# Five-layer graph network: scan lines from PSUM to SBUF, scans cut into eight pieces, and a second PSUM buffer for the one-hot product

## The edit

`turned` becomes an SBUF tile of the same size. Each scan is issued as eight instructions of 8 features, 8 x 28 = 224 elements each; only the last one counts up the semaphore. `ps_pick`, the PSUM tile of the one-hot product, gets two buffers in place of one, so that TensorE waits for the addition of the chunk before last. Eight one-hot matrices in place of five are made ahead of `add_parts`.

```diff
--- before.py
+++ after.py
@@ -48,6 +48,7 @@
 assert PICKED % PAIR == PICKED_LAST % PAIR == 0
 RING = 10
 MIDDLE = 8
+FEW = 8
 DH = D // 2
 CENTRE = N // 2
 LAYERS = 5
@@ -1046,9 +1047,9 @@
                 with ExitStack() as ctx2:
                     sb, ps = tiles(ctx2, "sage_edges")
                     hots = sb("hots", [NB, RING, source_rows.xt * P], BF16)
-                    ps_pick = ps("ps_pick", [P, 1, source_rows.xt // PAIR, 512])
+                    ps_pick = ps("ps_pick", [P, 2, source_rows.xt // PAIR, 512])
                     got = sb("got", [P, 2, TC, D])
-                    turned = ps("ps_lines", [P, D * W1])
+                    turned = sb("turned", [P, D * W1])
                     mask_max = sb("mask_max", [P, D * W1], BF16)
                     mask_sum = sb("mask_sum", [P, D * W1], BF16)
                     both = sb("both", [P, TC, 2 * D])
@@ -1119,17 +1120,20 @@
                                 out3, out, mask, keeps, joins = ((max3, run_max, mask_max, ALU.min, ALU.max),
                                                                  (sum3, run_sum, mask_sum, ALU.mult, ALU.add))[which]
                                 Chain(dve, schain, c * 2 + which)(v.tensor_copy(in3[:, :, 0:1], out3[:, :, TC:W1]))
-                                v.tensor_tensor_scan(out[:], mask[:], turned[:], 0.0, keeps, joins).then_inc(scanned, 1)
+                                for f0, n in pieces(D, FEW):
+                                    at = slice(f0 * W1, (f0 + n) * W1)
+                                    ins = v.tensor_tensor_scan(out[:, at], mask[:, at], turned[:, at], 0.0, keeps, joins)
+                                ins.then_inc(scanned, 1)
                                 dve.wait_ge(scanned, c * 2 + (which + 1))
 
                             def add_parts(i, k, g):
-                                source_rows.add_parts(dve, nc, ps_pick, got, L * NCH + i, k, g, L, 1)
+                                source_rows.add_parts(dve, nc, ps_pick, got, L * NCH + i, k, g, L, 2)
 
                             def step(i, k, g, g_next):
 
-                                hots_of(i + 1, 1 - k, g_next, 0, 5)
+                                hots_of(i + 1, 1 - k, g_next, 0, 8)
                                 add_parts(i, k, g)
-                                hots_of(i + 1, 1 - k, g_next, 5, 14)
+                                hots_of(i + 1, 1 - k, g_next, 8, 14)
                                 scan(i, k, g, 0)
                                 hots_of(i + 1, 1 - k, g_next, 14, 19)
                                 scan(i, k, g, 1)
@@ -1149,7 +1153,7 @@
                         def _(pe):
                             with pe.Fori(0, NCH // 2) as g:
                                 for k in range(2):
-                                    source_rows.pick(pe, nc, ps_pick, hots, parts, L * NCH + g * 2 + k, k, 1)
+                                    source_rows.pick(pe, nc, ps_pick, hots, parts, L * NCH + g * 2 + k, k, 2)
 
                 with ExitStack() as ctx2:
                     sb, ps = tiles(ctx2, "sage_nodes")
```

## What the kernel has to compute

```python
def sage_conv(x, src, dst, n_nodes, wl, bl, wr):
    xj = x[src]
    deg = segment_sum(ones, dst)
    amax = where(deg > 0, segment_max(xj, dst), 0)
    amean = segment_sum(xj, dst) / maximum(deg, 1.0)
    return concatenate([amax, amean], axis=-1) @ wl.T + bl + x @ wr.T
...
for i in range(5):
    h_res = h
    h = sage_conv(h, src, dst, n, conv_wl[i], conv_bl[i], conv_wr[i])
    h = silu(layer_norm(h, ln_g[i], ln_b[i]) + (x_res if i == 0 else h_res))
```

## The kernel as it stood

| | before |
|---|---|
| median of the timed runs | 7708.3 us |
| the profiled execution: its own time, its span | 7704.84 us, 7703.1 us |
| PE, DVE, ACT, POOL busy over the span | 58%, 65%, 35%, 70% |
| PE, DVE, ACT, POOL busy from 4300 to 4500 us, inside one layer's chunks | 154.65, 158.03, 102.32, 154.60 us of 200 |
| granted TensorE clock from 4300 to 4500 us | 0.88 |
| L1086 ends (used half of `got` free), two chunks in a row | 4315.62 us, 4341.47 us |

### Its profile

How to read it: one execution, slowest core, us unless ns; L and a number is a source line. 1 busy time by engine, 2 the same in 40 slices (tenths; PEclk the granted TensorE clock), 3 DMA queues, 4 the chain that set the end, 5 groups by cost and what they waited for, 6 DMA issues and landing times. The chain is left out here.

```text
span 7703.1 us, 118993 instructions
## 1 busy us (share of the span) xinstructions
PE 4429.5 (58%) x42954; PEld 4184.8 (54%) x42954; DVE 4991.1 (65%) x8224; ACT 2668.2 (35%) x1466; POOL 5425.5 (70%) x4485
## 2 busy tenths in 40 slices
PE   4211111111026777677767777677766777588985
PEld 4211111111026777577666776577766777478884
DVE  7644445544227787687867778687767878566663
ACT  0221112121003555355544555355544545223331
POOL 3588888888705777577766777577766777267773
PEclk9655555555558898799988899798978998677786
DMA  5455444454312333233332333233322333122221
GB/s 240 82 75 72 71 71 70 78 75 73 34 74 72 108 106 102 67 102 107 103 94 78 100 108 100 68 108 100 108 88 80 107 102 108 39 64 76 75 73 33
DMA packets 445054, 672.33 MB, mean 87 GB/s; under 512 B 219617, under 2 KB 324989, under 8 KB 423219
## 3 DMA queue, kind: packets, MB, share of 16 engines
q0 software_dynamic: 241728, 193.11, 16.5%
q10 hardware_dynamic: 25920, 291.97, 9.5%
q1 hardware_dynamic: 177348, 186.60, 8.5%
HBM read 275.02 MB, written 396.14 MB: 87 GB/s over the span
## 5 line engine op out<-in xcount | busy, mean ns | idle before, releaser
L226 POOL DMA_INDIRECT sage_edges_got<-h_rows,all_index x2850 | 2961.5, 1039 | 1258.3 <-issue 1243.4
L259 PE MATMUL sage_edges_ps_pick<-all_parts,sage_edges_hots 125*128 125x192 bf16 x30000 | 2877.0, 263 | 1019.1 <-DVE sage_edges_hots L248 726.8
L259 PEld LDWEIGHTS sage_edges_ps_pick<-all_parts,sage_edges_hots 125*128 125x128 bf16 x30000 | 2739.4, 105 | 1156.6 <-DVE sage_edges_hots L248 792.0
L885 POOL DMA_INDIRECT table<-scatter_sums,scatter_to_row x810 | 1563.8, 1931 | 301.7 <-issue 182.6
L248 DVE TENSOR_SCALAR sage_edges_hots<-all_picked_src,all_node_id 125x1024 bf16<-125x1024 f16 x3750 | 1564.1, 484 | 133.9 <-PE sage_edges_ps_pick L259 79.4
L226 POOL DMA_INDIRECT last_edges_got<-h_rows,all_index x630 | 608.9, 966 | 319.6 <-issue 319.6
L840 PE MATMUL scatter_ps_pick<-all_curv_part,scatter_turned_hot 125*128 125x25 bf16 x2430 | 70.1, 182 | 1276.9 <-DVE scatter_turned_hot L744 1276.9
L840 PEld LDWEIGHTS scatter_ps_pick<-all_curv_part,scatter_turned_hot 125*128 125x128 bf16 x2430 | 67.1, 104 | 1282.5 <-DVE scatter_turned_hot L744 1282.5
L1086 ACT ACTIVATE sage_edges_ps_lines<-sage_edges_got 128x1728 f32<-128x1728 f32 x150 | 472.6, 3151 | 747.2 <-DMA sage_edges_got<-h_rows,all_index 747.2
L1091 ACT ACTIVATE sage_edges_both<-sage_run_max 128x1728 f32<-128x1728 f32 x150 | 487.0, 3246 | 657.7 <-DVE sage_run_max L1122 657.7
L1094 ACT ACTIVATE sage_edges_both<-sage_run_sum 128x1728 f32<-128x1728 f32 x150 | 493.9, 3293 | 448.6 <-DVE sage_run_sum L1122 448.6
(11 more groups left out here) (310 smaller groups left out, 4815.5 us busy)
## 6 DMA issues: line engine op xcount, KB each, us to landing
scan_rows<-sage_edges_both ACTq DMA_DIRECT2D x150, 1728.0 KB
all_picked_src<-by_tile SPq DMA_DIRECT2D x180, 256.0 KB
sage_edges_got<-h_rows,all_index POOLq DMA_INDIRECT x2850
first_rows<-prep_zero SPq DMA_DIRECT2D x30, 877.5 KB
scatter_filled<-first_rows SPq DMA_DIRECT2D x30, 877.5 KB, 6.9
scatter_tile_src<-by_tile SPq DMA_DIRECT2D x30, 864.0 KB, 4.5
scatter_rows<-in_edge SPq DMA_DIRECT2D x30, 864.0 KB, 6.4
sum_rows<-last_edges_both ACTq DMA_DIRECT2D x30, 864.0 KB
```

The costliest lines, as they stand in the source:

```text
L226: pool.indirect_dma_start(got[:, k, i, :], None, rows, bass.IndirectOffsetOnAxis(ap=index[:, k, i:i + 1], axis=0)).then_inc(self.gathered[ ...
L259: ins = nc.tensor.matmul(ps_pick[:, k % buffers, j // PAIR, j % PAIR * 3 * D:(j % PAIR + 1) * 3 * D], hots[:, (k * NA + a) % RING, j * P:( ...
L885: pool.indirect_dma_start(tables[i % NT], bass.IndirectOffsetOnAxis(ap=to_row[:, k, i:i + 1], axis=0), sums[:, k, i, :], None, compute_op= ...
```

## Expected

GpSimd's indirect DMAs were taken to bound the layers' chunks. Waits under the SBUF scans, about 1.9 us a chunk, add 285 us over 150 chunks, with nothing off for the PSUM buffer: 7990 us, between 7840 and 8150.

## Timing with the edit

The edit cost 3.3% of the run time.

| | before | after |
|---|---|---|
| median of the timed runs | 7708.3 us | 7965.95 us (7950.49 to 7969.59) |
| ratio, 95% interval | | 1.0327 [1.0304, 1.035] |
| the profiled execution: its own time, its span | 7704.84, 7703.1 us | 7950.49, 7948.7 us |
| PE, DVE, ACT, POOL busy from 4300 to 4500 us | 154.65, 158.03, 102.32, 154.60 us | 139.50, 154.78, 96.32, 157.64 us |
| granted TensorE clock in that stretch | 0.88 | 0.86 |

A forecast was written before the change was run, and what follows sets the result against it.

The forecast's parts named there:

- GpSimd bounds the chunks, and a wait taken from TensorE is worth next to nothing: Layer chunks: 19 indirect DMAs make 25.5 us of a 25.85 us period; the second PSUM buffer gains next to nothing.
- A scan with its lines in SBUF shuts GpSimd out: Layer scans: with both inputs in SBUF, GpSimd's DMA stands still until the instruction ends, here 0.49 to 0.55 us a piece.
- GpSimd gets in between two of the eight pieces: Layer scans: cut in eight, each holds GpSimd only for one piece, about 0.55 us, not the whole scan.
- A DMA in a scan loses 0.25 to 0.45 us, and 5 to 6 fall into a chunk's scans: Layer scans, 8.8 us a chunk: DMAs falling into them lose about 1.9 us a chunk, 285 us over 150 chunks.
- Nothing else is in the sum: Whole kernel: only the DMAs' loss under the scans, 285 us, is counted; nothing is taken off for the PSUM buffer.
- VectorE's extra time fits into its idle time: Layer chunks: VectorE's own 1 us more a chunk is absorbed, as about a fifth of its period is idle.
- The way to the other side: Layer chunks: gaps nearly free for GpSimd, fewer DMAs meeting one-hot bursts give back 140 us, 7570 us; chance of faster 0.1.

## Looking back

### Why the prediction was right

The forecast was 7990 us, from 7840 to 8150; the kernel takes 7965.95 us, 3.27% more than before with an interval of 3.04 to 3.5%.

The main cause: with the lines in SBUF both inputs of each scan are read from SBUF, and GpSimd's indirect DMAs, which bound the chunks, wait for such an instruction to end. Their 2850 instructions are busy for 245.9 us more, and the span is 245.6 us longer. 218 us of that fall on the 730 DMAs that begin under a scan (1.243 us each, 0.944 us before); the rest, 28 us, is a net shift among DMAs that begin elsewhere. Four changed kernels show the cause. With the second PSUM buffer taken back the kernel takes 7941.3 us, so the loss is not the buffer's. With the scans in eight pieces and the lines left in PSUM it takes 7719.16 us, against 7712.31 us before, so it is not the pieces'. With the lines in SBUF and the scans whole it takes 8763.7 us, and one DMA per scan stands still to the scan's end, 4.43 us where a free one takes 0.94 us. With the mask of the sum scan alone moved to PSUM the kernel with one PSUM buffer falls from 7941.3 to 7851.94 us, and the DMAs under that scan go back from 1.26 to 0.946 us while those under the other stay at 1.22 us.

The steps, one by one:

- *GpSimd bounds the chunks, and a wait taken from TensorE is worth next to nothing.* It held: within a layer nothing but 0.30 us passes between two DMAs, before and after, and two PSUM buffers (7965.95 us) are not faster than one (7941.3 us).
- *A scan with its lines in SBUF shuts GpSimd out, as the scan of the kernel's scatter stage does, which reads SBUF alone.* It held. That stage had a DMA of 5.26 us beside a scan of 3.95 us, where a free one takes 1.57 us; the whole scan in SBUF gave DMAs of 4.43 us beside a scan of 3.89 us. The Trainium skill, page "SBUF — State Buffer", section "Who interferes with whom", says that a VectorE instruction with two SBUF inputs contends with a GpSimd instruction that reads SBUF. For the indirect DMAs the trace agrees: 1.220 us with both inputs in SBUF, 0.946 us with one of them in PSUM.
- *GpSimd gets in between two of the eight pieces.* It held: the DMAs that begin under the pieces average 1.243 us and not over 4 us.
- *A DMA in a scan loses 0.25 to 0.45 us, and 5 to 6 fall into a chunk's scans: 285 us over 150 chunks.* The mechanism was right and the term was somewhat too large: 730 DMAs, 4.9 a chunk, lost 0.30 us each, which is 218 us. The 285 us stood for about 0.35 us at each of 5.5.
- *Nothing else is in the sum.* This missed by a small amount, and in the other direction: the DMAs that begin under one-hot matrices lose 299 us in place of 257 us, for a reason that no run isolates, and the remaining DMAs give back 14 us, so that 218 + 42 - 14 = 246 us. That the forecast of 285 us came nearer to the whole than to its own term is luck: one error was 67 us too much, the other 28 us too little.
- *VectorE's extra time fits into its idle time.* It held: the pieces alone, 4.20 us where a whole scan takes 3.89 us, left the time at 1.0006 of the time before, with an interval of 0.9996 to 1.0016.
- *The way to the other side*, in which GpSimd slips into the gaps nearly free and steadier TensorE work thins out the bursts, did not come: under pieces a DMA pays 0.30 us, and the one-hot matrices cost GpSimd 299 us where they cost 257 us.

### What to carry to other kernels

Where GpSimd's indirect DMAs bound a stage, look at what VectorE runs when each begins: a scan that reads two SBUF inputs held one DMA up to its end here (4.34 us on average), and cutting it into eight pieces made the wait short but left one at every DMA that began under them (1.24 us, where a free one takes 0.94 us). Moving one of the two inputs to PSUM took the wait away, whether it was the lines or, for the sum scan, the mask. PSUM space spent on that was worth 3% here (7719.16 us against 7941.3 us, both with eight pieces and one buffer), while about the same space spent on a second buffer for an engine that waits anyway was worth nothing; so before PSUM is given to another tile, ask what its present use keeps apart.

### What the runs showed of the hardware

- A wait under a whole scan is long but rare. With the scans whole and in SBUF, the DMA that meets one starts 0.1 to 0.4 us after the scan and ends 0.75 to 0.77 us after the scan's end in all 290 cases, where a free one takes 0.944 us in all. So it is held once, about 0.2 us after its start (0.944 - 0.76), an estimate from these numbers: its length is the rest of the scan plus a constant.
- Eight pieces of 224 elements add 0.31 to 0.35 us to a scan of 1792 (4.20 and 4.24 us against 3.89 us); the profile gives each piece 602 ns, but they start 0.52 us apart, so neighbouring pieces overlap.
- The place of the lines does not change a scan's own time: 3.886 us with them in PSUM, 3.891 us with them in SBUF.
- VectorE's addition out of PSUM, a reduction of 1.75 us, leaves a DMA that begins under it at 0.943 us in the changed kernel, while the DMAs that begin under one-hot matrices, built from SBUF, take 1.21 us on average before the change and 1.26 us after it. The Trainium skill, page "SBUF — State Buffer", section "Who interferes with whom", has both: it lists `tensor_scalar`, which builds the one-hot matrices, among the operations that can take the ports that VectorE shares with GpSimd, and says that `tensor_reduce` never contends on trn2. The trace agrees in both rows.
